# Four-stage token network: the first three stages put out features on partitions, the token scale carried as a root

## The diff under test

Stages 0 to 2 swap the operands of the product: the weights are loaded and the features' activations stream, so an output tile holds 128 features of all 512 tokens and is the next stage's input without a transpose. The token's scale then lies along the free axis. It isn't multiplied in: a root of the token's sum of squares (tau, 128x512) times the bias column is added instead, and the true scale is put in at stage 3, whose product is as before. The squares of the four feature tiles are added up on VectorE, a matmul with ones sums them over the partitions, ScalarE takes the root, and VectorE a reciprocal, a product and a sum. Slices of the next batch's input product now stand behind each of stages 0, 1 and 2 (2, 3 and 3 of them). Six accumulations of the bias in the fold go from GpSimd to VectorE, and three bias rows are turned into columns.

```diff
+        feature_h, feature_l = (h_h, z_h, h_h, z_h), (h_l, z_l, h_l, z_l)
+        Y_BANK, S_BANK, P_BANK, NORM_BANK = KT, 0, 1, 3
+        FILL = ((0, 1), (2, 3, 4), (5, 6, 7))
...
         # sync, batch
+                    sp.wait_ge(path_mm, 2 * KT)
+                    sp.wait_ge(xlo, (b + 2) * KT)
+                    sp.dma_start(path_t[:, :, :], xt[b + 2]).then_inc(x_in, 16)
...
         # gpsimd
-            for n, k in enumerate(POOL_ACC):
...
+            def carried_scale(b):
+                pool.wait_ge(rho_in, b + 1)
+                scale_chain(2 * NT, NT, rho_done)
...
         # scalar
-            def z_high(b, st, i):
-                nc.scalar.activation(z_h[:, :, i * P:(i + 1) * P],
-                                     bank[TURN_BANK + t % 2][:, :].rearrange("p (k t) -> p k t", k=KT),
-                                     ACT.Copy).then_inc(zhi, 1)
+            def z_high(b, st, m):
+                act.wait_ge(v_done, b * 16 + st * KT + m + 1 + NT)
+                nc.scalar.activation(feature_h[st + 1][:, m, :], work[:, m, :], ACT.Copy).then_inc(zhi, 1)
+            def square(b, st, m):
...
+                nc.scalar.activation(squares[n % 2], work[:, m, :], ACT.Square).then_inc(squared, 1)
+            def norm_root(b, st):
+                act.wait_ge(norm_mm, b * 3 + st + 1)
+                nc.scalar.activation(tau, bank[NORM_BANK][:, :], ACT.Sqrt).then_inc(tau_root, 1)
...
+            def batch(b, with_next):
+                if b == 0:
+                    bias_rows(2)
+                    act.wait_ge(llo, KT)
+                if with_next:
+                    for k in range(KT):
+                        x_high(b + 1, k)
+                for m in range(KT):
+                    feature_tile(b, 0, m)
+                    if b == 0 and m in (1, 2):
+                        stage_tile(2, m + 1)
+                if b == 0:
+                    bias_rows(3)
+                if with_next:
+                    p_high(b + 1, bank[P_BANK])
+                    if b == 0:
+                        last_rows()
+                    for s in FILL[0]:
+                        next_gate(b, s)
+                norm_root(b, 0)
+                for m in range(KT):
+                    feature_tile(b, 1, m)
+                if with_next:
+                    for s in FILL[1]:
+                        next_gate(b, s)
+                norm_root(b, 1)
+                for m in range(KT):
+                    feature_tile(b, 2, m)
+                    if with_next and m < 2:
+                        turn_sin(b + 1, 2 * m, turn)
+                        turn_sin(b + 1, 2 * m + 1, turn)
+                if with_next:
+                    for s in FILL[2]:
+                        next_gate(b, s)
...
         # vector
-                if l == 0 and k in POOL_ACC:
-                    return
...
+            def feature_out(b, st, m):
...
+                    dve.wait_ge(tau_done, b * 2 + st)
+                    nc.vector.scalar_tensor_tensor(work[:, m, :], tau, column, bank[Y_BANK + m][:, :],
+                                                   ALU.mult, ALU.add).then_inc(v_done, 1)
+            def square_add(b, st, m):
...
+                    last = nc.vector.tensor_tensor(sum_sq, sum_sq, squares[n % 2], ALU.add)
+                last.then_inc(added, 1)
+            def feature_tile(b, st, m):
+                feature_out(b, st, m)
+                if m:
+                    square_add(b, st, m - 1)
+                z_low(b, st, m)
+            def norm_tau(b, st):
+                dve.wait_ge(tau_root, b * 2 + st + 1)
+                own.inc(nc.vector.reciprocal(tau_q, tau), dve)
+                own.inc(nc.vector.tensor_tensor(tau_q, bank[NORM_BANK][:, :], tau_q, ALU.mult), dve)
+                nc.vector.tensor_tensor(tau, tau, tau_q, ALU.add).then_inc(tau_done, 1)
...
+            def batch(b, with_next):
+                if b == 0:
+                    bias_centre(2)
+                if with_next:
+                    for k in range(KT):
+                        x_low(b + 1, k)
...
+                for m in range(KT):
+                    feature_tile(b, 0, m)
+                    if b == 0 and m in (1, 2):
+                        stage_tile(2, m + 1)
+                square_add(b, 0, KT - 1)
+                if b == 0:
+                    bias_centre(3)
+                if with_next:
+                    p_low(b + 1, bank[P_BANK])
...
+                norm_tau(b, 0)
+                for m in range(KT):
+                    feature_tile(b, 1, m)
+                square_add(b, 1, KT - 1)
+                norm_tau(b, 1)
+                for m in range(KT):
+                    feature_tile(b, 2, m)
+                square_add(b, 2, KT - 1)
...
         # tensor
+                            if st < STAGES - 1:
+                                passes = ((w_h[:, s], src_h[:, k, :]), (w_h[:, s], src_l[:, k, :]),
+                                          (w_l[:, s], src_h[:, k, :]))
+                            else:
+                                passes = ((src_h[:, k, s], w_h), (src_h[:, k, s], w_l), (src_l[:, k, s], w_h))
...
-            def transpose_tile(b, st, i):
...
+            def norm_product(b, st):
+                pe.wait_ge(added, sums(b, st, KT - 1))
...
+                if st < 2:
+                    last = nc.tensor.matmul(bank[NORM_BANK][:, :], ones[:, :], sum_sq, start=True, stop=True)
+                else:
+                    for i in range(NT):
+                        last = nc.tensor.matmul(bank[NORM_BANK][:, i:i + 1], sum_sq[:, i * P:(i + 1) * P],
+                                                ones[:, 0:1], start=True, stop=True)
+                last.then_inc(norm_mm, 1)
+            def next_slice(b, s):
+                pe.wait_ge(s_act, (b + 1) * NSLICE + s - 1)
...
+            def batch(b, with_next):
+                for st in range(STAGES):
+                    if with_next or st == 0:
+                        for i in range(NT):
+                            stage_product(b, st, (i,))
                     else:
+                        stage_product(b, st, (0, 1), (range(KT - 1), (KT - 1,)), st - 1)
+                        stage_product(b, st, (2,))
+                        stage_product(b, st, (3,))
+                    if with_next and st < STAGES - 1:
+                        if st == 0:
...
+                            p_product(b + 1, bank[P_BANK])
+                        for s in FILL[st]:
+                            next_slice(b, s)
...
+                        norm_product(b, st)
```

More of the change, by code:

```diff
@@ L141, in build @@
         gb = fold[:, KT - 1, :].rearrange("p (a b) -> p a b", a=2)
+        squares = [fold[:, 0, 0:D], fold[:, 0, D:2 * D]]
+        sum_sq, tau, tau_q = fold[:, 1, 0:D], fold[:, 1, D:2 * D], fold[:, 2, 0:D]
+        feature_h, feature_l = (h_h, z_h, h_h, z_h), (h_l, z_l, h_l, z_l)
         turn = [mod[:, 0, :], mod[:, 1, :], raw[:, 2, 0:D], raw[:, 2, D:2 * D]]
@@ L208, in build @@
         bias_done = sem("bias_done")
+        col_set = sem("col_set")
+        row_set = sem("row_set")
         y_mm = sem("y_mm")
@@ L212, in build @@
         p_mm = sem("p_mm")
-        t_mm = sem("t_mm")
         v_done = sem("v_done")
+        squared = sem("squared")
+        added = sem("added")
+        norm_mm = sem("norm_mm")
+        tau_root = sem("tau_root")
+        tau_done = sem("tau_done")
+        rho_in = sem("rho_in")
+        rho_done = sem("rho_done")
         sq_done = sem("sq_done")
@@ L245, in build @@
         at = {step: g for g, step in enumerate(STEPS)}
-        POOL_ACC = (5, 7, 9, 11, 13, 15)
         def acc_value(e):
-            return e - sum(k < e for k in POOL_ACC)
+            return e
         def raw_value(g):
@@ L297, in stage_bank, with sums, x_source @@
             return bank[ENT_BANK[st // 2] + k][:, :]
+        Y_BANK, S_BANK, P_BANK, NORM_BANK = KT, 0, 1, 3
+        FILL = ((0, 1), (2, 3, 4), (5, 6, 7))
+        SUMS = 3 + 4 + 4
         def spread_bank(n):
[L301 to L315, removed]
+            return bank[KT + n] if n < 2 else bank[NORM_BANK]
+        def sums(b, st, m):
+            return b * SUMS + (max(m, 1) if st == 0 else 3 + KT * (st - 1) + m + 1)
+        def x_source(bb):
+            return amp if bb < 2 else path_t
         block = ctx.enter_context(nc.Block())
@@ L341, in _ @@
                     was, wl, wk = STEPS[g - RING]
[L342 to L345, removed]
+                    if was == "E":
                         sp.wait_ge(acc_done, acc_value(wl * FT + wk + 1))
@@ L462, in token_scale @@
                 own.inc(nc.gpsimd.tensor_tensor(var[:, c], var[:, c], newton_b[:, one], ALU.add), pool)
-                nc.gpsimd.tensor_tensor(rstd[:, c], root[:, c], var[:, c], ALU.mult).then_inc(r_done, 1)
+                nc.gpsimd.tensor_tensor(rstd[:, c], root[:, c], var[:, c], ALU.mult).then_inc(done, 1)
+            def carried_scale(b):
+                pool.wait_ge(rho_in, b + 1)
```

(235 more changed lines are left out.)

148 lines of the change are left out of this document (53 added, 95 removed).

## The program it belongs to

```python
# x: (4, 512, 512); one low-rank adapter per batch
c   = x @ W.T + ((x @ A[idx].T) @ Bm[idx].T) * scaling[idx]
amp = sigmoid(c @ amp_w + amp_b)
ph  = tanh(c @ ph_w + ph_b) * pi
h   = (cos(ph) + sin(ph)) * amp
for l in range(2):
    e = h @ ent_w[l] + ent_b[l]
    h = layer_norm(h + e @ ent_pw[l] + ent_pb[l], ln3_g[l], ln3_b[l])
    t = einsum('bsd,pdf->pbsf', h, path_w[l]) + path_b[l]
    h = layer_norm(h + sum_p(t * (cos(phase[l]) + sin(phase[l]))), ln4_g[l], ln4_b[l])
return x + h
```

## Baseline

| | |
|---|---|
| time of the profiled execution | 443.31 us |
| its span | 441.4 us |
| granted TensorE clock, mean | 0.995 |
| TensorE matmul busy | 430.8 us (98%) |
| VectorE busy | 243.5 us (55%) |
| ScalarE busy | 229.4 us (52%) |
| GpSimd busy | 145.7 us (33%) |
| TensorE's share of the chain of waits | 86% |
| TensorE's share of that chain on the stage product's line (L1025) / input slices (L1108) / transposes (L1173) | 31% / 20% / 4% |

### Profiler output for the unedited kernel

One profiled execution on the slowest core, in us unless ns is written; L12 is line 12 of the kernel. 1 busy time (PEld: TensorE's weight loads), 2 busy tenths in 40 slices (PEclk: granted clock), 3 DMA queues, 4 the chain that ended last, 5 costly groups with the idle time before them and its releaser, 6 DMA issues.

```text
span 441.4 us, 5574 instructions
## 1 busy us (share of the span) xinstructions
PE 430.8 (98%) x1990; PEld 351.5 (80%) x1990; DVE 243.5 (55%) x329; ACT 229.4 (52%) x432; POOL 145.7 (33%) x294
## 2 busy tenths in 40 slices
PE   8999999999999999999999999999999999999993
PEld 7888887888887886788887778888778888878882
DVE  4776798685396766541246643124674404464456
ACT  5726543785974775343932633583253458233351
POOL 3291294120130007411017553001864300287321
PEclk9999999999999999999999999999999999999998
DMA  8673647484173400000004300000520000022002
GB/s 272 246 285 110 227 165 235 148 284 145 50 244 117 185 1 1 1 0 0 1 24 157 131 0 1 0 1 25 189 98 0 2 0 1 0 95 97 0 1 95
DMA packets 12846, 40.12 MB, mean 91 GB/s; under 512 B 2322, under 2 KB 2322, under 8 KB 11796
## 3 DMA queue, kind: packets, MB, share of 16 engines
q1 hardware_dynamic: 12532, 37.68, 24.9%
q10 hardware_dynamic: 288, 2.10, 1.3%
HBM read 34.53 MB, written 5.24 MB: 90 GB/s over the span
## 4 chain that ended last, share of the span: by engine, by line
PE 86%; DVE 6%; ACT 3%; issue 3%; POOL 2%; DVEq 0%; ACTq 0%; POOLq 0%
PE bank L1025 31%; PE bank L1038 25%; PE bank L1108 20%; PE bank L1173 4%; DVE work L944 2%; PE bank L1112 2%; PE bank L1076 2%; ACT bank L698 2%; DVE work L926 1%; PE bank L1047 1%; DVE work L930 1%; PE bank L1088 1%; DVE raw L974 1%; PE bank L1134 1%; ACT x_h L575 1%
## 5 line engine op out<-in xcount | busy, mean ns | idle before, releaser
L1025 PE MATMUL bank<-stage_h,z_h 128*128 128x512 f32 x192 | 78.1, 407 | 0.2
L1025 PE MATMUL bank<-stage_h,z_l 128*128 128x512 f32 x192 | 75.5, 393 | 0.0
L1025 PE MATMUL bank<-stage_l,z_h 128*128 128x512 f32 x192 | 75.1, 391 | 0.0
L698 ACT ACTIVATE bank<-work 128x512 f32<-128x512 f32 x64 | 38.4, 600 | 59.6 <-DVE work L930 31.6
L930 DVE SCALAR_TENSOR_TENSOR work<-bank,rstd,bias 128x512 f32<-128x512 f32 x48 | 36.0, 750 | 59.2 <-PE bank L1025 59.1
L457 POOL TENSOR_TENSOR var<-sumsq,eps_sum 128x2 f32<-128x2 f32 x31 | 7.1, 229 | 184.7 <-ACT bank L698 184.7
L689 ACT ACTIVATE z_h<-bank 128x512 fp32r<-128x512 f32 x48 | 28.6, 596 | 74.5 <-PE bank L1173 74.2
L1108 PE MATMUL bank<-x_h,mb_h 128*128 128x512 f32 x128 | 50.6, 396 | 0.0
L1108 PE MATMUL bank<-x_h,mb_l 128*128 128x512 f32 x128 | 50.0, 390 | 0.0
L1108 PE MATMUL bank<-x_l,mb_h 128*128 128x512 f32 x128 | 49.9, 390 | 0.0
L936 DVE TENSOR_TENSOR z_l<-bank,z_h 128x512 fp32r<-128x512 f32 x48 | 33.1, 689 | 27.1 <-ACT z_h L689 27.1
(11 more groups left out here) (167 smaller groups left out, 917.4 us busy)
## 6 DMA issues: line engine op xcount, KB each, us to landing
raw<-in_ent SPq DMA_DIRECT2D x24, 512.0 KB, 4.3
work<-in_ent SPq DMA_DIRECT2D x8, 512.0 KB, 4.7
raw<-in_xr SPq DMA_DIRECT2D x4, 1024.0 KB, 4.8
out<-raw SPq DMA_DIRECT2D x16, 256.0 KB, 2.5
raw<-in_path SPq DMA_DIRECT2D x6, 512.0 KB, 4.2
fold<-in_ap SPq DMA_DIRECT2D x8, 256.0 KB, 6.0
amp<-in_xt SPq DMA_DIRECT2D x2, 1024.0 KB, 5.1
amp<-in_xt ACTq DMA_DIRECT2D x2, 1024.0 KB, 4.8
```

The lines of the kernel that those rows point to most:

```text
L698: nc.scalar.activation(bank[SQUARE_BANK][:, :], work[:, i, :], ACT.Square, accum_out=sumsq[:, n:n + 1]).then_inc(sq_done, 1)
L1025: last = nc.tensor.matmul(dst, a, b, start=n == 0, stop=n == len(passes) - 1)
```

## A guess before measuring

TensorE was taken to bound every batch before. From 443 us, 13 us of matmul work fell away and stalls of 8, 5 (batch 0) and 6 us (last batch) were added: 449 us, range 437 to 459.

## Measured

Change in run time: +7.5%.

The changed kernel takes 476.14 us (median of 4 runs, 474.86 to 477.62) against 442.9 us; the ratio is 1.075, 95% interval 1.0718 to 1.0786. It is 33 us slower, outside the predicted range of 437 to 459.

The account below looks back on a forecast made before the run.

Parts of the forecast that it names:

- The transposes: On TensorE, 48 sets of transposes at 0.45 us each, 21.6 us, all on the path, would fall away.
- the new sums: Sums of squares added to TensorE: eight full-width at 0.86 us, 6.9 us, and four narrow, about 2 us together.
- the four narrow ones: Four narrow sums of squares added to TensorE, forecast at about 2 us together.
- The reciprocal costs: VectorE's wide reciprocal, without a measured row, was bounded by one pass, 0.75 us, and by 3.7 passes, 2.8 us.
- the upper bound: Reciprocal at 3.7 passes, 2.8 us, from a power's 725 ns beside a multiply's 197 ns on GpSimd.
- eight repeated divide steps: Estimate for the wide reciprocal on VectorE: 8 passes, 4 to 6 us, making the time about 457 us.
- the new scale (tau) comes about 7 us after the sum: Chain between stages: with the reciprocal at 2.8 us, tau comes about 7 us after the sum of squares.
- gates behind the features: In batches with a next one, gates queue behind features on ScalarE: 2 to 3 us of stall each, 8 in all.
- The stalls: Added waits: 8 us in batches with a next one, about 5 in batch 0, about 6 in the last.
- The strongest way to the other side: Reciprocal costs 0.75 us, slices cover tau in three batches, most of 13 us stays: 437 us; faster given 0.28.

## Looking back

### Why the prediction was wrong

The direction was right (slower) and the size was not: 449 us was forecast, 476.1 measured, the range ended at 459.

The main cause of the measured slowdown is the wide reciprocal of the new scale chain. It takes 3.35 us, eight times, on one engine, and the features of stages 1 and 2 wait for it, and behind them the gates of the next batch: with it replaced by a one-pass multiply (which leaves out the correction of the root) the kernel took 459.1 us, 17.0 less; with root, reciprocal and both passes left out 456.5 us. The second cause, separate from it, is the first input slice of the next batch, whose low-rank input is made behind the features of stage 0 and which, in batch 0, waits for stage 2's last weight tile: with the low-rank input made early it took 465.9 us, 10.2 less. Together the two edits gave 445.7 us, 30.5 of the 33 us. A third part cuts across both: after these gaps TensorE ran at 1.2 GHz for a while. With idle gaps filled by matmuls that nobody reads the kernel took 467.4 us, 8.7 less.

Point by point:

- *The transposes are worth 21.6 us on the path and the new sums cost some 9 us.* The mechanism held. The sums cost 0.87 us each at full width and 0.80 us for the four narrow ones together: 8 x 0.87 + 4 x 0.80 = 10.2 us, so 11.4 us of matmul work fell away, 13 were forecast; the four narrow ones, 3.2 us, had been put at 2. With the scale chain left out and the low-rank input early, at full clock in the middle batches, such a batch held 73.05 us of matmuls against 75.49 before.
- *The reciprocal costs between 0.75 and 2.8 us.* It was 3.35 us, over the upper bound, which came from another engine's power. This is 0.55 us at eight places, 4.4 us at most of the 27 us by which the forecast was too low. From the Trainium skill, VectorE: DVE Perf Modes, section "First, the fixed hardware budget", the prediction had taken eight repeated divide steps and estimated 4 to 6 us; the trace has 3.35 us, about six times the slope of a plain pass ((3353 - 150) / 511 = 6.3 ns a column against (691 - 150) / 511 = 1.06), so the page points the right way and the measured number is lower.
- *At the upper bound the new scale (tau) comes about 7 us after the sum, and gates behind the features cost 8 us in three batches.* Both were near. It came 6.8 and 7.6 us after the sum in batch 0 and 5.5 us in the last batch, where no table load stands in the chain; TensorE waited 6.6 us for gates.
- *The stalls are 8 us in three batches, 5 in batch 0 and 6 in the last: 19 in all.* This step failed, in size. The span grew by 32.8 us although 11.4 us of work went, so stalls and slow clock are 44 us. By batch, with 2.9 us of work gone from each: 11 us in batch 0 (7 to 8 forecast), 8.4 and 9.3 in batches 1 and 2 (under 3 each), 15.6 in the last (6).
- That step lacked three things. First, the forecast had no wait at the first slice of batches 1 and 2, and TensorE stood there 3.8 us twice: the features of stage 0 start 9 us after the previous batch's last product, as VectorE is still at that batch's last two tiles, and the slice's low-rank input is made behind these features. In batch 0 the wait was foreseen, at 5 us, and was 7.6. Second, the last batch's loop of sum, root, reciprocal, two passes, four feature tiles and the products between them takes 17.2 us a stage, where four tiles took 12.8, and was added up too short: with root, reciprocal and both passes left out the last batch was 10.2 us shorter. Another 2.5 us lie behind its last matmul (10.0 us to the end, 7.5 before), where the forecast had nothing. Third, the sum held no term for the clock: it priced every matmul as at full clock, and a forecast of 19 us of idle time on an engine that was hardly idle before should have carried one. Filling the gaps gave 8.7 us back.
- *The strongest way to the other side: a cheap reciprocal makes the kernel faster, 437 us.* A one-pass op in its place gave 459.1 us, and even without the whole chain 456.5. The kernel would not have been faster on that account.

With both causes out the kernel is still 2.9 us over the one before, and of the 44 us of stalls and slow clock some 14 are left: by batch 3.8, 2.3, 2.3 and 5.6 us. TensorE ends its last matmul at 433.7 us of the span, at 433.9 before, so the stalls left ahead of it eat up the work that fell away. The overrun lies behind the last matmul, 9.9 us against 7.5: GpSimd has the scale of the last stage's first two token tiles ready at 434.6 us instead of 431.9, and VectorE takes the last tile only behind them, at 436.96 instead of 434.77. This is read from the traces; no run moved it.

### What to carry to other kernels

Work taken off the busiest engine is worth nothing until each dependency that the new form adds is timed as a loop, engine by engine: here the old tiles were independent by token, and of the new ones by feature a product needs all four as its input. A wide reciprocal is about five plain passes, and a per-token scalar that cost 2 columns on GpSimd off the path became 512 columns on it. Where the bounding engine was hardly idle, price a new gap above its length, for the clock behind it.

### What was unexpected of the hardware

VectorE's reciprocal takes 0.15 us on 128x1 and 3.35 us on 128x512, where a plain pass takes 0.69 us; the kernel before had no wide one. TensorE fell to 1.2 GHz after gaps of 7.6 and 3.8 us, and in the last batch after a row of gaps of about 1 us each with work between; filling the gaps kept the granted mean at 0.995 (0.967 without). With both causes out, single gaps of 2.0 us in batches 1 and 2 left the mean granted clock of each of them at 1.00.
